# Starting the next attention stage inside the end of the stage before it

## The edit

The transpose of a layer's first tile (turn -1 of `att_tile`), on TensorE and VectorE, moves into the end of the stage before: the step `SUPER` of the cross attention, and the place ahead of the last MLP group (`before_last`). The building of the rotary tables (`layer_tables`) moves ahead of these. At the first border turn 0 moves too: on TensorE ahead of the last step of the cross attention, on VectorE and GpSimd into that step. ScalarE keeps its order. `s_M` is now awaited by TensorE at turn 1. SyncE issues four shifted tiles ahead of the MLP weights instead of two. The loop over layers becomes two copies of its body on TensorE and VectorE, and one written-out copy on GpSimd in place of a loop of one turn; ScalarE keeps the loop.

```diff
-def att_loop(eng, tile, base, n, lead_in, drain):
-
-
-
+def att_need_of(eng, base):
 
 
     def need(sem, value, times=1):
         if not isinstance(value, int) or value > 0:
             eng.wait_ge(sem, base * times + value)
-    for t in range(-1, 8):
+    return need
+
+
+def att_loop(eng, tile, need, first, n, lead_in, drain):
+
+
+    for t in range(first, 8):
         lead_in(need, t)
         tile(need, t, t % 4)
...
-def mlp_loop(eng, group, need, n):
+def mlp_loop(eng, group, need, n, before_last=None):
 
 
     group(need, 0, 0)
...
     with eng.Fori(1, n // 2 - 1) as k:
         group(need, k * 2, 0)
         group(need, k * 2 + 1, 1)
-    for g in range(n - 2, n + 1):
+    for g in range(n - 2, n):
         group(need, g, g % 2)
+    if before_last is not None:
+        before_last()
+    group(need, n, n % 2)
...
             def first_shifted_tiles(base):
                 sp.wait_ge(s_ready, base + GROUP)
-                shifted_tile(base, 0, 0)
-                shifted_tile(base, 1, 1)
+                for t in range(4):
+                    shifted_tile(base, t, t % 2)
 
             def moved_tiles(base):
                 sp.wait_ge(s_ready, base + pairs)
-                shifted_tile(base, 2, 0)
-                shifted_tile(base, 3, 1)
...
+                    if u == 4 and isinstance(s, int) and s == SUPER:
+                        att_tile(att_need_of(pe, 0), -1, 3)
                     if valid(n - 8, UNITS):
                         cross_out(n - 8, s - 1, hh, b4)
...
-            with pe.Fori(0, LAYERS) as lay:
-                li = lay * pairs
-                gi = lay * groups
-                gi3 = lay * (3 * groups)
-                pe.wait_ge(s_lw, lay * (16 * LW) + 16 * LW)
-                pe.wait_ge(s_ws, lay * 2 + 2)
-                pe.wait_ge(s_M, lay * 1 + 1)
-                need = mlp_need(pe, gi, gi3)
+            body(0, 0)
+            body(1, 1)
+            with pe.Fori(1, SUPER // 2 - 1) as k:
+                body(k * 2, 0)
+                body(k * 2 + 1, 1)
+            for s in range(SUPER - 2, SUPER + 1):
+                body(s, s % 2)
+            pe.wait_ge(s_lw, 16 * LW)
+            pe.wait_ge(s_ws, 2)
+            att_tile(att_need_of(pe, 0), 0, 0)
+            body(SUPER + 1, (SUPER + 1) % 2)
+
+            def layer(lay):
+                need = mlp_need(pe, lay * groups, lay * (3 * groups))
 
                 def lead_in(att_need, t):
-                    pass
+                    if t == 0:
+                        pe.wait_ge(s_lw, lay * (16 * LW) + 16 * LW)
+                        pe.wait_ge(s_ws, lay * 2 + 2)
+                    if t == 1:
+                        pe.wait_ge(s_M, lay + 1)
+
+                def next_tokens():
+                    if lay + 1 < LAYERS:
+                        att_tile(att_need_of(pe, (lay + 1) * pairs), -1, 3)
...
-                att_loop(pe, att_tile, li, pairs, lead_in, drain)
-                mlp_loop(pe, mlp_group, need, groups)
+                att_loop(pe, att_tile, att_need_of(pe, lay * pairs), 0 if lay else 1, pairs, lead_in, drain)
+                mlp_loop(pe, mlp_group, need, groups, next_tokens)
+
+            for lay in range(LAYERS):
+                layer(lay)
...
-                att_loop(act, att_tile, lay * pairs, pairs, lead_in, drain)
+                att_loop(act, att_tile, att_need_of(act, lay * pairs), -1, pairs, lead_in, drain)
...
+                        if u == 6 and isinstance(s, int) and s == SUPER:
+                            att_tile(att_need_of(dve, 0), -1, 3)
                         if u in (5, 6):
                             x1_stats(2 * s - 9 + u, u - 5)
                         if u == 7:
                             x1_normalise(2 * s - 4, 0)
+                    if u == 1 and isinstance(s, int) and s == SUPER + 1:
+                        att_tile(att_need_of(dve, 0), 0, 0)
...
+            def layer_tables(lay):
+                dve.wait_ge(s_lw, lay * (16 * LW) + 16 * LW)
+                dve.tensor_tensor(RT[:, :, 0, :], rot[:, 0:2, :], qks[:, :, :], ALU.mult)
+                for o, s_ in ((0, 32), (32, 0)):
+                    last = dve.tensor_tensor(RT[:, :, 1, s_:s_ + 32], rot[:, 2:4, o:o + 32],
+                                             qks[:, :, s_:s_ + 32], ALU.mult)
+                last.then_inc(s_rt, 1)
+                dve.wait_ge(s_rt, lay * 2 + 1)
+                dve.wait_ge(s_pm, 2)
+                wait(dve, M["te"], lay * groups)
+                dve.memset(scratch[:, 3:4], 0.0)
+                dve.tensor_copy(lng[:, :], lnp[:, bass.ds(lay, 1)])
+                dve.tensor_copy(lnb[:, :], lnp[:, bass.ds(lay + LAYERS, 1)]).then_inc(s_rt, 1)
...
+            body(SUPER - 2, 0)
+            body(SUPER - 1, 1)
+            layer_tables(0)
+            body(SUPER, 0)
+            body(SUPER + 1, 1)
...
+                def next_tokens():
+                    if lay + 1 < LAYERS:
+                        layer_tables(lay + 1)
+                        att_tile(att_need_of(dve, (lay + 1) * pairs), -1, 3)
...
-                att_loop(dve, att_tile, li, pairs, lead_in, drain)
-                dve.wait_ge(A["res"], li + pairs)
+                att_loop(dve, att_tile, att_need_of(dve, lay * pairs), 0 if lay else 1, pairs, lead_in, drain)
+                dve.wait_ge(A["res"], lay * pairs + pairs)
                 dve.memset(scratch[:, 1:2], 0.0).then_inc(s_A, 1)
                 dve.wait_ge(s_mw, lay * (16 * MW) + 16 * MW)
                 dve.memset(scratch[:, 3:4], 0.0)
-                mlp_loop(dve, mlp_group, need, groups)
+                mlp_loop(dve, mlp_group, need, groups, next_tokens)
+
+            for lay in range(LAYERS):
+                layer(lay)
...
+                    if u == 3 and isinstance(s, int) and s == SUPER + 1:
+                        att_tile(att_need_of(pool, 0), 0, 0)
...
-                att_loop(pool, att_tile, lay * pairs, pairs, lead_in, drain)
+                att_loop(pool, att_tile, att_need_of(pool, lay * pairs), 0 if lay else 1, pairs, lead_in, drain)
                 mlp_loop(pool, group, need, groups)
 
-            with pool.Fori(0, LAYERS - 1) as lay:
+            for lay in range(LAYERS - 1):
```

More of the change, by code:

```diff
@@ L1173, in body @@
                         softmax_second(n, b4)
[L1175 to L1188, removed]
             def rotated(w, p):
@@ L1308, in mlp_group @@
                     dve.tensor_tensor(y, y, b2t[:, None, :].to_broadcast([P, GROUP, DIM]), ALU.add).then_inc(s_ready, GROUP)
[L1310 to L1314, removed]
-                def lead_in(att_need, t):
[L1317 to L1329, removed]
@@ new lines, in _ @@
+            body(0, 0)
+            dve.wait_ge(s_in[1], 32)
+            body(1, 1)
+            dve.wait_ge(s_xp, 16)
+            body(2, 0)
+            body(3, 1)
+            with dve.Fori(2, SUPER // 2 - 1) as k:
+                body(k * 2, 0)
+                body(k * 2 + 1, 1)
+            body(SUPER - 2, 0)
[3 more added lines that the diff above has]
+            body(SUPER + 1, 1)
+            x1_normalise(pairs - 1, 1)
+            dve.wait_ge(s_xa, pairs)
@@ L1331, in drain, with layer @@
+            dve.memset(scratch[:, 1:2], 0.0).then_inc(s_A, 1)
+            def layer(lay):
+                need = mlp_need(dve, lay * groups, lay * (3 * groups))
+                def lead_in(att_need, t):
+                    pass
+                def next_tokens():
+                    if lay + 1 < LAYERS:
+                        layer_tables(lay + 1)
+                        att_tile(att_need_of(dve, (lay + 1) * pairs), -1, 3)
                 def drain(att_need):
@@ L1454, in body @@
                                            rc[:, b4, :, None].to_broadcast([P, 4, KEYS]), ALU.mult).then_inc(s_pn, 1)
[L1456 to L1467, removed]
             def exp_bias(need, j, slot):
@@ L1510, in att_tile @@
                     last.then_inc(A["ad"], 1)
+            body(0, 0)
+            body(1, 1)
+            pool.wait_ge(s_set, 1)
+            pool.wait_ge(s_xp, 16)
+            with pool.Fori(1, SUPER // 2 - 1) as k:
+                body(k * 2, 0)
+                body(k * 2 + 1, 1)
+            body(SUPER - 2, 0)
+            body(SUPER - 1, 1)
+            attention_weights_low(0)
+            body(SUPER, 0)
+            body(SUPER + 1, 1)
             def mlp_rstd(need, g):
```

## What the kernel has to compute

```python
x = x + tanh(g_xattn[0]) * xattn(ctx, layernorm(x), mask, ...)
y = layernorm(x)
for l in range(2):
    h = shift_token(y)                      # second half of each token comes from the token before
    q, k, v = split(h @ wqkv[l])            # 8 heads of 64
    q, k = l2norm(q) * qs, l2norm(k) * ks   # then rotary with xpos scales
    y = y + local_attention(q, k, v) @ wo[l]
    h = layernorm(shift_token(y)) * ln_g + ln_b
    a, g = split(h @ w1[l] + b1[l])
    y = y + (a * gelu(g)) @ w2[l] + b2[l]
x = x + tanh(g_ffn[0]) * y
```

## Where the time went without the edit

| | us |
|---|---|
| median of 3 runs (1132.27 to 1136.23) | 1135.1 |
| profiled execution, its own time | 1132.97 |
| span of the profiled execution | 1130.9 |
| TensorE busy | 1056.2 (93%) |
| VectorE busy | 861.7 (76%) |
| ScalarE busy | 883.3 (78%) |
| GpSimd busy | 686.2 (61%) |
| mean granted TensorE clock | 0.991 of full |

### Profiler output for the unedited kernel

One profiled execution on the slowest core, in us unless ns is written; L12 is line 12 of the kernel. 1 busy time (PEld: TensorE's weight loads), 2 busy tenths in 40 slices (PEclk: granted clock), 3 DMA queues, 4 the chain that ended last, 5 costly groups with the idle time before them and its releaser, 6 DMA issues.

```text
span 1130.9 us, 32636 instructions
## 1 busy us (share of the span) xinstructions
PE 1056.2 (93%) x10680; PEld 941.1 (83%) x10680; DVE 861.7 (76%) x2120; ACT 883.3 (78%) x2695; POOL 686.2 (61%) x980
## 2 busy tenths in 40 slices
PE   6899999999999999987899999979969999999897
PEld 6799999999999999985688888868747888888786
DVE  4677777787787778667778788868777878886696
ACT  2788888888888888873899999963348999998532
POOL 4555555556555555435888888831258888887144
PEclk9999999999999999998999999999999999999999
DMA  9500000000010000001111111110011111110001
GB/s 198 118 1 2 2 1 0 0 0 0 0 42 2 0 0 0 1 1 33 31 30 34 29 28 29 29 46 5 1 46 29 34 29 28 30 32 22 1 19 56
DMA packets 75055, 27.99 MB, mean 25 GB/s; under 512 B 56883, under 2 KB 72925, under 8 KB 74846
## 3 DMA queue, kind: packets, MB, share of 16 engines
q1 hardware_dynamic: 73244, 26.53, 10.1%
q10 hardware_dynamic: 1730, 0.43, 0.2%
HBM read 12.30 MB, written 2.10 MB: 13 GB/s over the span
## 4 chain that ended last, share of the span: by engine, by line
PE 46%; POOL 22%; ACT 12%; issue 10%; DVE 7%; ACTq 1%; POOLq 1%; DVEq 0%
PE bank L478 7%; PE bank L505 6%; PE bank L460 6%; PE bank L680 6%; PE bank L494 5%; POOL XC L1508 4%; ACT Pr L822 4%; POOL qr L1508 4%; POOL Pf L1476 4%; PE bank L469 3%; ACT Pf L904 3%; PE bank L702 2%; POOL XC L1491 2%; PE bank L558 2%; DVE mx L1044 2%
## 5 line engine op out<-in xcount | busy, mean ns | idle before, releaser
L1453 POOL TENSOR_TENSOR Pr<-Pr,rc 128x512 f32<-128x512 f32 x128 | 133.2, 1040 | 146.9 <-DVE rc L1048 146.9
L822 ACT ACTIVATE Pr<-bank,mx 128x128 f32<-128x128 f32 x512 | 180.5, 369 | 9.8 <-DVE mx L1044 9.6
L904 ACT ACTIVATE Pf<-bank,fb,rn 128x64 f32<-128x64 f32 x512 | 157.9, 422 | 2.7 <-POOL fb L1471 2.7
L558 PE MATMUL bank<-Whl,hTh 128*128 128x512 f32 x384 | 133.5, 429 | 6.8 <-DVE hTl L1246 6.8
L478 PE MATMUL bank<-KT,QP 128*128 128x128 f32 x1024 | 135.2, 275 | 0.4 <-ACT Pr L822 0.4
L805 ACT ACTIVATE QP<-bank 128x512 f32<-128x512 f32 x128 | 76.6, 599 | 64.3 <-PE bank L460 64.2
L478 PEld LDWEIGHTS bank<-KT,QP 128*128 128x128 f32 x1024 | 125.7, 191 | 0.9 <-ACT Pr L822 0.6
L1096 DVE TENSOR_TENSOR PTl<-bank,PTh 128x512 fp32r<-128x512 f32 x128 | 88.5, 692 | 37.8 <-ACT PTh L810 37.4
L822 ACT ACTIVATION_READ_ACCUMULATOR Pr<-bank,mx 128x1 f32 x512 | 107.0, 209 | 0.0
L1508 POOL TENSOR_TENSOR XC<-XC 128x512 f32<-128x512 f32 x64 | 80.7, 1281 | 22.9 <-DVE XC L1192 22.7
L952 ACT ACTIVATE QP<-bank,b1g 128x512 f32<-128x512 f32 (+1 forms) x48 | 32.9, 686 | 74.4 <-PE bank L680 74.4
(11 more groups left out here) (178 smaller groups left out, 3452.0 us busy)
## 6 DMA issues: line engine op xcount, KB each, us to landing
VX<-V SPq DMA_DIRECT2D x128, 64.0 KB, 2.2
yc<-XC SPq DMA_DIRECT2D x64, 32.0 KB
yc<-XC SPq DMA_DIRECT2D x128, 15.8 KB
XC<-in_ctx SPq DMA_DIRECT2D x1, 1664.0 KB, 23.4
XC<-in_x SPq DMA_DIRECT2D x1, 1664.0 KB, 25.5
out<-XC SPq DMA_DIRECT2D x3, 512.0 KB, 3.2
QP<-in_L_xattn_Wkv SPq DMA_DIRECT2D x1, 1024.0 KB, 7.5
XC<-in_L_ffn_wqkv SPq DMA_DIRECT2D x2, 512.0 KB, 3.7
```

What stands on the lines that cost most here:

```text
L558: last = nc.tensor.matmul(bank[bk][:, :], l[:, slot, :], r[:, col:col + 512], start=(k == 0), stop=(k == 2))
L822: last = act.activation(Pr[:, u4, i, :], sv[:, i, :], ACT.Exp, bias=mx[:, u4, i:i + 1], accum_out=sm[:, u4, i:i + 1])
L904: last = act.activation(Pf[:, slot, c, e, :], bank[5 + e][:, c * SEQ:(c + 1) * SEQ], ACT.Exp, bias=fb[:, slot, c, e:e + 1], scale=rn[:, sl ...
L1453: pool.tensor_tensor(Pr[:, b4, :, :], Pr[:, b4, :, :], rc[:, b4, :, None].to_broadcast([P, 4, KEYS]), ALU.mult).then_inc(s_pn, 1)
```

## Expected

The prediction took GpSimd to bound the attention, about 6.7 us a tile, unaltered. Gains at the two borders, 2.5 + 4.2 = 6.7 us, took 1135.1 to 1128.4 us, 8 in 10 between 1122.5 and 1134.0.

## Timing with the edit

Faster: a run takes 0.73% less time than it did.

The changed kernel takes 1125.75 us (median of 5 runs, 1123.63 to 1126.12) against 1134.44 us of the kernel before (median of 5 runs, 1131.38 to 1136.23): ratio 0.9927, 95% interval 0.9913 to 0.9941. The profiled execution took 1123.63 us, the fastest of the five.

The account below looks back on a forecast made before the run.

Parts of the forecast that it names:

- the loop's turn: Second border: VectorE waits only for its layer loop's turn, transpose and copy, 2.84 us in the chain; the turn goes.
- a tile keeps its period: Attention stage: GpSimd's rotary additions, scalings and softmax products take most of the chain, about 6.7 us a tile, unaltered.
- Second border: MLP of layer 0 to layer 1: projection from about 822.6 us, rotation from 824.0 instead of 828.3, 4.2 us gained.
- First border: Cross attention to layer 0: first projection at about 520.0 us, 4.2 us earlier, of which 2.5 us counted as kept.
- the forecast's 524.7 us: First border: the flag freeing the second tile moves from 521.6 to about 524.7 us, behind tile 0's two rotations.
- that order for the second tile: First border: the last cross residuals' statistics still lie between the flag and the second tile's rotations; no separate size given.
- The way to slower: Longer programs and VectorE's fixed order stall TensorE beyond the borders' gain, its clock drops: about 1140 us; slower 0.09.

## Afterwards

### Why the prediction was right in its sum and wrong in two of its terms

The forecast was 1128.4 us, 6.7 us faster, made of 2.5 us at the border from cross attention to layer 0 and 4.2 us at the border from layer 0's MLP to layer 1. Measured: 1125.75 us against 1134.44, ratio 0.9927 (0.9913 to 0.9941), and 0.9944 (0.9927 to 0.9961) in a second set of runs. In the traces, counted from the cross attention's last softmax maximum, the program is 6.8 us shorter (two traces of each kernel: 621.8 us before, 615.0 after). The timed medians differ by 8.7 us in the first set of runs and by 6.0 in the second; the traces lie between. The start of the program, left out here, moves by 1.4 us between two traces of the same kernel.

- **Main cause: the layers written out as straight code.** With that alone, and every tile in its old place, the kernel took 1126.77 us against 1132.69 (ratio 0.994, 0.9916 to 0.9964), and 3.8 us of the 6.8 were there in the trace. It works in two ways. VectorE has no layer loop to turn: with only TensorE written out, VectorE began the next layer's first low part 2.4 us after its input was ready (2.67 us of issue ahead of it), and 0.3 us after with VectorE written out too. And TensorE's written-out code shortens the attention itself: written out on TensorE alone, the one trace taken is 2.4 us shorter, four tiles take 26.48 us instead of 26.59, and none of that is at a border. The prediction counted the loop's turn, inside its 4.2 us, but said that a tile keeps its period because GpSimd's work bounds it and is not altered. That step failed. The loop of dependences runs through TensorE as well: behind GpSimd's scaling of the keys TensorE's transposes wait on a register instruction, of 68 ns in the loop and 32 ns written out, and at one tile of four the transposes and GpSimd's next normalisation both came 0.07 us earlier, which is most of the 0.11 us that four tiles gain. A share of a chain says who is busy on it, not that the hand-overs on it are fixed.
- **Second border: right.** The forecast was 4.2 us, for the transposing and the low part in VectorE's wait for the last down product and for the loop's turn. Layer 1's first rotations start 1.34 us after layer 0's last MLP residual instead of 5.71, 4.4 us earlier. From that residual to the ninth attention maximum of layer 1 the traces take 73.1 and 74.1 us before and 69.0 and 68.9 after: 4.2 to 5.1 us. The layers written out bring about 2 of these (71.55), the early first tile the rest. With the early tile at this border and none at the first, the kernel took 1125.22 us, level with the full change.
- **First border: forecast 2.5 us, worth about nothing.** From the cross attention's last softmax maximum to layer 0's first attention maximum it got longer, from 34.7 us to 35.4, and to the end of layer 0 the changed kernel takes 317.4 to 317.6 us against 317.7 with the layers written out alone. The projection does start at once behind the cross attention, and the rotations do hold back the flag for the second tile. But levelled at that softmax maximum the flag comes after 22.8 and 21.9 us in the two traces of the changed kernel, and the forecast's 524.7 us are 20.5. The sum left out the rotary tables. They were moved ahead of the last softmax units, where VectorE's split of the probabilities is what TensorE waits for, and they ran against GpSimd's scaling of the probabilities: two operations of 0.35 us took 1.20 us, TensorE's wait grew from 1.31 to 2.46 us, and the cross attention's last product ended 1.0 and 1.8 us later. With the tables built one step later it ended where it did before the change, the flag came after 20.9 us, close to the forecast, and the stretch fell to 33.6 us, 1.1 us under the kernel before; the kernel took 1124.71 us, which is not clear of the changed kernel's 1125.56 and 1125.75.
- **What else keeps the first border from its 2.5 us** is read from the traces and was not tried. The first tile's rotations end 3.5 and 4.3 us earlier, but VectorE takes its sums of squares behind the last cross residuals and their statistics, 25.0 and 24.2 us after the softmax maximum where it was 24.8; so GpSimd's scaling hardly moves, and TensorE waits for it, 2.46 and 3.00 us. The forecast had that order for the second tile and left it out for the first. The transposes behind this wait start 0.9 and 1.7 us earlier than before, but took 1.76 and 1.97 us instead of 1.09, and the granted clock from 30 to 35 us after the softmax maximum is 0.70 and 0.65 of 2.4 GHz instead of 1.00, a stretch partly at the lower level of 1.2 GHz. A low clock at this border is nothing new in itself: the kernel before had 0.50 and 0.66 from 525 to 535 us, the changed one 0.72 and 0.66.
- **The way to slower did not come as a whole.** It was that longer programs and VectorE's fixed order would cost more than the borders give, for about 1140 us. The order did cost something, at the first border, as told above, and less than the rest gave. The low part behind ScalarE's table load cost VectorE no wait at the first border, and the longer programs cost no time that a trace shows.

So the total was right by luck in part: a term that was missing (2.4 us inside the stages, TensorE's code) made up for one that was too large (2.5 us at the first border). Only the second border came as it was worked out.

### What to carry to other kernels

The turn of a loop over a long body can stand on the path where a stage's first work waits for the engine that takes it; here it was 2.4 us on VectorE. Look for idle time put down to issue at the start of a loop's turn, and try writing out loops of few turns first, before any work is moved: here that alone gave more than half of the gain. Code that is moved into the end of a stage was free here only where the engine that got it idled (the tables and the low part at the second border); put it behind the last instruction that another engine waits for, and follow each tile through to the hand-over that the next engine waits for, since rotations that end earlier gained nothing while their sums of squares stayed where they were. And a change of 0.6% at two borders can't be judged by one trace of each kernel: level the traces at a mark ahead of the change, and take a second trace to see what the clock and the start do by chance.

### What the runs showed of the hardware that was not expected

- VectorE's turn of the layer loop took 2.4 to 2.7 us of issue. The Trainium skill, "Runtime: NRT & Kernel Launch", section "Instruction fetch mechanics", says that a taken branch to code outside the window at hand makes the sequencer fetch before it goes on; the traces agree with a stall there (2.67 us with the loop, 0.30 us of waiting for ScalarE without it). The profile's DMA has a queue of packets called instruction: two of 8 KB begin inside that stall (822.5 and 824.0 us), and none from 819 to 825 us with VectorE written out too. Whose packets they are is not recorded, so the fetch as the cause fits but is not shown.
- VectorE's table operations with two inputs from SBUF took 1.20 us for two while GpSimd's scaling of 128x512 ran, ending 0.08 us behind it, and 0.35 us away from it. A normalisation of 0.35 us took 1.41 us beside GpSimd's rotary additions and ended 0.09 us behind them, ahead of the flag for the second tile (timeline after, VectorE and GpSimd):

```profile
521.28 2.49 POOL L1527 TENSOR_TENSOR XC<-XC 128x512 f32<-128x512 f32 x2 [1.77 <-DVE XC L1197]
...
522.45 1.41 DVE L1105 TENSOR_SCALAR XC<-X,MX,RX 128x128 f32<-128x128 f32 x1
```

  The Trainium skill, "SBUF — State Buffer", section "SBUF: two separate sides", says that a GpSimd operation and a VectorE operation with two SBUF inputs (where the GpSimd operation reads SBUF) or in a two-port mode hold a shared pair of ports against each other for a whole instruction. The tables agree. The normalisation has one such input, and no run shows which mode it ran in.
- TensorE's clock at a border does not repeat from trace to trace of the same program: 0.74 at 845 to 850 us in one trace of the kernel before, 0.68 at 835 to 840 us in the other. The stretch from layer 0's last MLP residual to layer 1's ninth attention maximum, in which both lie, differed by 0.9 us.
